# Two softmax attentions: scores from two fp32r passes over stacked parts of q and k

**Profiler page.** The page is one execution under the profiler, slowest core; times in us unless marked ns, Lnnn a source line. Parts: engine busy times, 40 slices in busy tenths (PEclk is TensorE's granted clock), DMA queues, the critical chain, the costliest instruction groups (busy, mean ns, idle before and its releaser), DMA issues. The chain is left out here.

```text
span 2826.7 us, 41904 instructions
## 1 busy us (share of the span) xinstructions
PE 2446.0 (87%) x13880; PEld 1683.2 (60%) x13880; DVE 1451.7 (51%) x4299; ACT 754.3 (27%) x1295; POOL 694.2 (25%) x891
## 2 busy tenths in 40 slices
PE   7999994786999999759489999999999748888885
PEld 3444444663656566547377888888888624444454
DVE  4565556336564747443553333333334666556556
ACT  2444442440101101234222222222222103233321
POOL 0000004223443545343211222222221001122210
PEclk8999995898999999869789999999999768898887
DMA  5920005223000000142400000000000000000000
GB/s 183 331 87 0 0 0 185 90 79 114 1 0 0 0 0 0 60 167 87 147 1 16 16 1 16 16 16 1 16 1 1 27 0 1 1 0 1 1 0 30
DMA packets 70437, 119.71 MB, mean 42 GB/s; under 512 B 4688, under 2 KB 61520, under 8 KB 68240
## 3 DMA queue, kind: packets, MB, share of 16 engines
q1 hardware_dynamic: 63472, 99.15, 10.9%
q0 software_dynamic: 6816, 18.69, 1.8%
HBM read 61.37 MB, written 56.44 MB: 42 GB/s over the span
## 5 line engine op out<-in xcount | busy, mean ns | idle before, releaser
L856 PE MATMUL banks<-back 32*128 32x512 f32 (+3 forms) x1088 | 351.7, 589 | 33.5 <-DVE back L866 31.6
L1720 PE MATMUL banks<-lin_parts 128*128 128x512 f32 x1152 | 308.1, 413 | 19.0 <-DVE lin_parts L1976 15.6
L1093 ACT ACTIVATE back<-banks 128x1024 f32<-128x1024 f32 (+3 forms) x256 | 219.1, 863 | 299.1 <-PE banks L977 298.9
L1911 DVE TENSOR_TENSOR lin_rows<-banks,back 128x512 f32<-128x512 f32 x128 | 88.5, 691 | 390.5 <-PE banks L1733 390.5
L977 PE MATMUL banks<-back 32*128 32x512 f32 (+3 forms) x1024 | 268.1, 568 | 5.7 <-ACT back L849 4.0
L1720 PEld LDWEIGHTS banks<-lin_parts 128*128 128x128 f32 x1152 | 213.4, 194 | 76.1 <-issue 31.5
L856 PEld LDWEIGHTS banks<-back 32*128 32x128 f32 x1088 | 140.9, 198 | 173.2 <-DVE back L866 82.1
L870 DVE TENSOR_REDUCE back<-banks 128x1 f32<-128x512 f32 x272 | 175.5, 685 | 101.5 <-PE banks L856 98.4
L2041 POOL TENSOR_TENSOR lin_rows<-lin_rows,back 128x256 f32<-128x256 f32 x112 | 82.7, 739 | 453.3 <-ACT back L1874 451.8
L1514 POOL TENSOR_TENSOR lin<-lin 128x512 f32<-128x512 f32 x80 | 101.5, 1269 | 243.2 <-DVE lin L1451 243.2
L1327 PE MATMUL banks<-xt,back 128*128 128x512 f32 x320 | 150.2, 614 | 10.1 <-PEq L407 10.1
(11 more groups left out here) (274 smaller groups left out, 4656.9 us busy)
## 6 DMA issues: line engine op xcount, KB each, us to landing
sorted_rows<-empty_tile SPq DMA_DIRECT2D x16, 2064.0 KB, 19.7
moe<-ffn SPq DMA_DIRECT2D x16, 768.0 KB, 5.1
moe<-sorted_rows SPq DMA_DIRECT2D x78, 129.0 KB, 2.1
moe<-results SPq DMA_DIRECT2D x16, 512.0 KB, 4.9
back<-p_raw SPq DMA_DIRECT2D x8, 1024.0 KB, 4.9
lin_late<-p_late SPq DMA_DIRECT2D x2, 2048.0 KB, 10.7
back<-p SPq DMA_DIRECT2D x1, 3600.0 KB, 17.0
back<-p SPq DMA_DIRECT2D x2, 1792.0 KB, 8.2
```

The source lines that it names most:

```text
L856: nc.tensor.matmul(bank[:, 0:n], qs[head_rows[j], hg, qi * P:(qi + 1) * P], ks[head_rows[j], hg, 0:n], start=True, stop=True).then_inc(D.f ...
L1093: nc.scalar.activation(pt[:, (kt % 2) * 2 + pair, :, q0:T], two[:, :, q0:T], ACT.Exp, scale=0.25).then_inc(A.free.s, 2)
L1720: mm = nc.tensor.matmul(bank[:], wp[:, a, m, kd, r * P:(r + 1) * P], xp[:, b, x, kd, :], start=((a, x, kd) == (0, 0, 0)), stop=((a, x, kd) ...
```

**Starting point.**

- time, median of 3 (lowest to highest): 2831.32 us (2829.17 to 2832.49)
- profiled execution: time, span: 2828.6 us, 2826.7 us
- busy over the span: PE, DVE, ACT, POOL: 87%, 51%, 27%, 25%
- three batches of the first attention, 142 to 426 us: PE, DVE, ACT, POOL busy: 280.06, 166.28, 123.57, 12.49 us
- the same stretch: granted TensorE clock: 1.00
- causal attention, 2343 to 2760 us: PE, DVE, ACT, POOL busy: 362.49, 240.01, 126.96, 86.22 us
- the same stretch: granted TensorE clock: 0.87

**Computes.**

```python
q = (x @ Wq.T).reshape(B, T, h, dh).transpose(0, 2, 1, 3)
k = (x @ Wk.T).reshape(B, T, h, dh).transpose(0, 2, 1, 3)
...
att = jnp.einsum('bhqd,bhkd->bhqk', q, k) / jnp.sqrt(jnp.float32(dh))
p = jax.nn.softmax(att, axis=-1)
out = jnp.einsum('bhqk,bhkd->bhqd', p, v)
return out.transpose(0, 2, 1, 3).reshape(B, T, D) @ Wo.T
...
tmp = jnp.einsum('bshd,hdl->bhsl', q, absorbed_k)
scores = jnp.einsum('bhsl,btl->bhst', tmp, c_kv) / np.sqrt(DH)
scores = jnp.where(mask[None, None], scores, -jnp.inf)
attn = jax.nn.softmax(scores, axis=-1)
```

**Modification.** q and k are projected with the weights of a head twice in its 32 rows. ScalarE copies them out in four steps instead of two, and GpSimd makes, in four products and sums, `qa` (q rounded to fp32r above, its remainder below), `ka` (k rounded, in both halves), `qb` (q rounded above; the negated maximum in two parts below) and `kb` (k's remainder above, ones below). A score matmul becomes two fp32r matmuls into one bank, `qa` by `ka` and `qb` by `kb`; the product of the two remainders is left out. VectorE splits the maximum in two with three instructions where there was one. The projections of a group move from the end of a group to its second key tile (the fourth in the causal attention's third group).

```diff
-    qs = sb("qs", [P, HG, T])
-    ks = sb("ks", [P, HG, T])
+    parts = c.carve(c.parts, 0)
+    qa = parts("qa", [P, HG, T], F32R)
+    qb = parts("qb", [P, HG, T], F32R)
+    ka = parts("ka", [P, HG, T], F32R)
+    kb = parts("kb", [P, HG, T], F32R)
+    signed = parts("signed", [P, T], F32R)
+    max_hi = parts("max_hi", [P, NT, HJ], F32R)
+    q_low = sb("q_low", [P, T])
+    k_up = sb("k_up", [P, T])
+    k_hi = sb("k_hi", [P, T])
...
-    def keep_qk(act, it, hg):
+    def keep_qk(act, it, hg, k, first=False):
+        if not (first and k == 1):
+            act.wait_ge(c.qk_parts.s, c.qk_parts.at(it, k - 1))
         act.wait_ge(A.full.s, A.may_read(it, 2))
-        nc.scalar.activation(qs[:, hg, :], A.read("q", hg)[:], ACT.Identity)
-        nc.scalar.activation(ks[:, hg, :], A.read("k", hg)[:], ACT.Identity, bias=ones_row)\
-            .then_inc(A.free.s, 2)
+        q, key = A.read("q", hg), A.read("k", hg)
+        nc.scalar.activation(signed[:], q[:], ACT.Identity, scale=plus_minus)
+        nc.scalar.activation(q_low[:], q[:], ACT.Identity, scale=lower).then_inc(c.q_taken.s, 1)
+        nc.scalar.activation(ka[:, hg, :], key[:], ACT.Identity)
+        nc.scalar.activation(k_up[:], key[:], ACT.Identity, bias=ones_rows, scale=upper).then_inc(A.free.s, 2)
+
+    def split_qk(pool, it, hg, k):
+        pool.wait_ge(c.q_taken.s, c.q_taken.at(it, k))
+        nc.gpsimd.tensor_tensor(qa[:, hg, :], q_low[:], signed.bitcast(F32), ALU.add)
+        nc.gpsimd.tensor_tensor(qb[:, hg, :], signed.bitcast(F32), upper.to_broadcast([P, T]), ALU.mult)
+        pool.wait_ge(A.free.s, A.released(it, "k", hg))
+        nc.gpsimd.tensor_tensor(k_hi[:], ka[:, hg, :].bitcast(F32), upper.to_broadcast([P, T]), ALU.mult)\
+            .then_inc(c.k_masked.s, 1)
+        pool.wait_ge(c.k_masked.s, c.k_masked.at(it, k))
+        nc.gpsimd.tensor_tensor(kb[:, hg, :], k_up[:], k_hi[:], ALU.subtract).then_inc(c.qk_parts.s, 1)
 
     def scores(pe, it, hg, qi, j):
         n = (qi + 1) * P if causal else T
         pe.wait_ge(D.free.s, D.may_fill(it))
         bank = D.fill("max", hg, qi, j)
-        nc.tensor.matmul(bank[:, 0:n], qs[head_rows[j], hg, qi * P:(qi + 1) * P], ks[head_rows[j], hg, 0:n],
-                         start=True, stop=True).then_inc(D.full.s, 1)
+        mine = slice(qi * P, (qi + 1) * P)
+        nc.tensor.matmul(bank[:, 0:n], qa[head_rows[j], hg, mine], ka[head_rows[j], hg, 0:n], start=True, stop=False)
+        nc.tensor.matmul(bank[:, 0:n], qb[head_rows[j], hg, mine], kb[head_rows[j], hg, 0:n],
+                         start=False, stop=True).then_inc(D.full.s, 1)
...
-    def negate_max(dve, it, hg):
+    def negate_max(dve, it, hg, ve):
         dve.wait_ge(D.free.s, D.released(it, "max", hg, tiles[-1], MAX_ORDER[-1]))
-        nc.vector.tensor_scalar(slots[:, :, :, 0], mx, -1.0, None, ALU.mult).then_inc(c.max_ready.s, 1)
+        ve.link(nc.vector.tensor_scalar(max_hi[:], mx, -1.0, None, ALU.mult))
+        nc.vector.tensor_copy(slots[:, :, :, DH], max_hi.bitcast(F32))
+        nc.vector.scalar_tensor_tensor(out=slots[:, :, :, DH + 1], in0=mx, scalar=-1.0, in1=max_hi.bitcast(F32),
+                                       op0=ALU.mult, op1=ALU.subtract).then_inc(c.max_ready.s, 1)
...
-        nc.vector.tensor_tensor(qs[:, hg, :], qs[:, hg, :], bank[:], ALU.add).then_inc(D.free.s, 1)
+        nc.vector.tensor_tensor(qb[:, hg, :], qb[:, hg, :].bitcast(F32), bank[:], ALU.add).then_inc(D.free.s, 1)
...
-            pe.wait_ge(A.free.s, A.released(0, "k", 0))
+            pe.wait_ge(c.qk_parts.s, c.qk_parts.at(0, 1))
...
+    def qk_at(hg):
+        return NT - 1 if causal and hg == 2 else 1
...
-                        mm = nc.tensor.matmul(bank[:, q0:T], ks[head_rows[j], hg, kt * P:(kt + 1) * P],
-                                              qs[head_rows[j], hg, q0:T], start=True, stop=True)
+                        keys = slice(kt * P, (kt + 1) * P)
+                        nc.tensor.matmul(bank[:, q0:T], ka[head_rows[j], hg, keys], qa[head_rows[j], hg, q0:T],
+                                         start=True, stop=False)
+                        mm = nc.tensor.matmul(bank[:, q0:T], kb[head_rows[j], hg, keys], qb[head_rows[j], hg, q0:T],
+                                              start=False, stop=True)
                     mm.then_inc(A.full.s, 2)
...
+                    if hg == 1 and kt == NT - 1:
+                        turn_xn(nc, c, pe, it)
                     if hg == 2 and kt == 0:
-                        turn_xn(nc, c, pe, it)
-                    if hg == 2 and kt == 1:
                         pe.wait_ge(D.free.s, D.released(it, "xt", 1))
                         w.project_latent(pe, it)
-                    if hg == 2 and kt == NT - 1:
+                    if hg == 2 and kt == 2:
                         w.turn_latent(pe, it)
+                    if kt == qk_at(hg):
+                        qk(pe, it, (hg + 2) % HG)
...
-                        if hg and kt == 0:
-                            pe.wait_ge(A.free.s, A.released(it, "k", after))
+                        if kt == 0:
+                            pe.wait_ge(c.qk_parts.s, c.qk_parts.at(it, hg))
...
-                    qk(pe, it, (hg + 2) % HG)
                     turn_max(pe, it, after, hg + 1)
                     values(hg, NT - 1)
...
-                    keep_qk(act, it, (hg + 2) % HG)
+                        if kt == qk_at(hg):
+                            keep_qk(act, it, (hg + 2) % HG, hg + 1)
...
+                            if kt == qk_at(hg):
+                                split_qk(pool, it, (hg + 2) % HG, hg + 1)
+                    else:
+                        if hg:
+                            spread(hg - 1)
+                        split_qk(pool, it, (hg + 2) % HG, hg + 1)
                 spread(HG - 1)
 
...
-    return [rows(pad_heads(t(g["L1_attn_b_W_q"]), 2)), rows(wuk), rows(t(g["L1_attn_b_Wd_kv"])), wuv,
+    return [rows(twice(t(g["L1_attn_b_W_q"]))), rows(wuk), rows(t(g["L1_attn_b_Wd_kv"])), wuv,
...
+def twice(w_t):
+
+    return pad_heads(w_t, 0) + pad_heads(w_t, DH)
...
+        "plus_minus": np.where(p % HP < DH, 1.0, -1.0).astype(f).reshape(P, 1),
+        "lower": (p % HP >= DH).astype(f).reshape(P, 1), "upper": (p % HP < DH).astype(f).reshape(P, 1),
+        "ones_rows": ((p % HP >= DH) & (p % HP < DH + 2)).astype(f).reshape(P, 1), "first_slot": first_slot,
```

More of the change, by code:

```diff
@@ L832, in softmax_attention @@
     first_slot = c.small[:, c.at["first_slot"]:c.at["first_slot"] + HJ]
-    ones_row = c.small[:, c.at["ones_row"]:c.at["ones_row"] + 1]
+    plus_minus, lower, upper, ones_rows = (c.small[:, c.at[n]:c.at[n] + 1]
+                                           for n in ("plus_minus", "lower", "upper", "ones_rows"))
     A, D, O = c.A, c.D, c.O
@@ L887, in put_max @@
         bank = D.read("turn", hg)
-        nc.vector.tensor_tensor(qs[:, hg, :], qs[:, hg, :], bank[:], ALU.add).then_inc(D.free.s, 1)
+        nc.vector.tensor_tensor(qb[:, hg, :], qb[:, hg, :].bitcast(F32), bank[:], ALU.add).then_inc(D.free.s, 1)
     A.open(4)
     D.open(w.extra_uses + max_uses, whole=False)
-    c.first_step.open(w.links)
+    c.first_step.open(w.links + 1)
     c.max_ready.open(1)
+    c.q_taken.open(2)
+    c.k_masked.open(2)
+    c.qk_parts.open(2)
     if causal:
@@ L917, in _ @@
             act.wait_ge(c.s_small.s, 16)
-            keep_qk(act, 0, 0)
-            keep_qk(act, 0, 1)
+            keep_qk(act, 0, 0, 1, first=True)
+            keep_qk(act, 0, 1, 2, first=True)
         @block.vector
@@ L930, in _ @@
                     maximum(dve, 0, 0, qi, j)
-            negate_max(dve, 0, 0)
+            negate_max(dve, 0, 0, c.first_step)
             put_max(dve, 0, 0)
@@ L941, in _ @@
             nc.gpsimd.memset(v[:, :, :, 0:1], 1.0).then_inc(c.set_up.s, 1)
+            split_qk(pool, 0, 0, 1)
+            split_qk(pool, 0, 1, 2)
         @block.sync
@@ L945, in _ @@
             loads(sp)
-    for k in (A, D, c.first_step, c.max_ready):
+    for k in (A, D, c.first_step, c.max_ready, c.q_taken, c.k_masked, c.qk_parts):
         k.close(1)
@@ L958, in softmax_attention @@
     c.max_ready.open(HG)
+    c.q_taken.open(HG)
+    c.k_masked.open(HG)
+    c.qk_parts.open(HG)
     c.os_ready.open(HG)
@@ L962, in softmax_attention @@
         c.kt_ready.open(1)
-    c.ve.open(LN_LINKS + w.links)
+    c.ve.open(LN_LINKS + w.links + HG)
+    def qk_at(hg):
+        return NT - 1 if causal and hg == 2 else 1
     with nc.Block() as block:
@@ L1064, in _ @@
                 pe.wait_ge(D.free.s, D.released(it, "reciprocals", HG - 2))
-                pe.wait_ge(A.free.s, A.released(it, "k", 1))
+                pe.wait_ge(A.free.s, A.released(it, "s", HG - 1, NT - 1, HJ - 1))
                 for i in range(NT):
@@ L1120, in beside @@
                         normalise(hg - 1)
+                    if hg == 1 and kt == NT - 1:
+                        keep_xt(nc, c, dve, it)
                     if hg == 2 and kt == 0:
```

(34 more changed lines are left out.)

**Effect.** Slower: a run takes 5.2% more time than it did.

The changed kernel takes 2979.17 us (median; 2975.05 to 2982.78), against 2831.9 us for the kernel before beside it: a ratio of 1.0521, with a 95% interval of 1.0502 to 1.0539. It is 147 us slower, where 36 us faster was forecast. The profiled execution has a span of 2980.8 us.

The account below looks back on a forecast made before the run. The prediction took the round trip of bank, scores and maximum between TensorE and VectorE to set the pace. Its terms, -42 + 8 - 24 + 16 + 6 = -36 us, gave 2795 us, range 2755 to 2835.

Parts of the forecast that it names:

- Shorter passes shorten the round trip: First attention: two fp32r passes for two fp32 ones shorten each round trip by about 0.43 us; -42 us for 16 groups.
- The same in the causal attention: Causal attention: shorter passes give less because scores are shorter there, about -1.5 us a group, -24 us.
- Copies, VectorE's steps and the projections' new place: First attention: added VectorE steps +0.5 us, stall at the projections +1 us a group, with earlier turning cancelled; +8 us.
- maxima that are turned earlier: First attention, group end: the projections no longer hold up the turning of the maxima; -1 us a group.
- The clock in the first attention: First attention: the prediction's sum held no term for a change of TensorE's clock.
- GpSimd's four steps: Causal attention: four products, 1.04 us each, stand ahead of the masks and slow VectorE; +1 us a group, +16 us.
- filling the first group: Start of each attention: filling its first group costs +3 us, charged twice.
- The prediction's own way to a slower kernel: GpSimd's stall in full, +67 us in causal attention, half the first attention's gain: 2867 us; chance of slower 0.11.

**Why the prediction was wrong.**

The main cause: the change pays for two shorter passes with work around them that costs far more than they give. With the fp32r passes alone in the kernel before, the time was 2810 us, 23 us better than before. Adding ScalarE's four copies instead of two and VectorE's three steps on the maximum instead of one, with the projections where they had been, made it 2873 us (+67 us by the ratios). Moving the projections into the middle of a group made it 2897 us (+19 us). Making the parts of q and k with GpSimd's four steps, which is then the whole change, made it 2979 us (+85 us). The sum, -23 + 67 + 19 + 85 = +148 us, is the measured +147 us by construction, since each number is the step from one kernel to the next. In another order the shares differ: with fp32 passes put back into the changed kernel it took 2990 us, so there the fp32r passes are worth about 10 us, hardly clear of the noise, and not 23.

Point by point:

- *Shorter passes shorten the round trip: -42 us in the first attention.* Right, in the mechanism too. With the fp32r passes alone the first attention ended 39.0 us earlier (392.2 instead of 431.2 us), and VectorE's maxima waited 38.0 us in three batches instead of 61.9.
- *The same in the causal attention: -24 us.* Wrong in sign, and this was a step that the prediction never looked at: the clock. There the array had already been at a mean clock of 0.87; with the fp32r passes alone it fell to 0.72, with TensorE's matmuls waiting only 0.7 us for masks and 7.9 us more for VectorE's maxima, and a batch took 102.7 us instead of 99.2, about +14 us over four batches. Matmuls that the swap does not touch pay for it: those of the values went from a mean of 508 ns to 630, the projections of q from 799 to 1062. The Trainium skill, "TensorE: Matmul & The Clock Gate", Part 1, says that the clock has two levels and that a busy array is what lifts it. On the levels the traces agree: in a batch of the causal attention of the kernel before, the clock is 0.50 from 2455 to 2471 us and 1.00 from 2475 to 2503, and 0.87 in the 4 us between is a mean over both. On what lifts it they show less: there TensorE had been busy 1.71 of the 4 us before the fall, but with the fp32r passes alone it was busy 4.00 of 4 us from 2448 to 2452 and the clock still fell, to 0.51 in the next 4 us.
- *Copies, VectorE's steps and the projections' new place: +8 us in the first attention, nothing in the causal one.* This is the step that failed most, together with the step on GpSimd below. Measured by the runs: +67 us for the copies, the steps and the signal that the parts are ready, and +19 us for the place, over both attentions. The prediction allowed 0.5 us a group for VectorE's two added steps and 1 us for the projections' new place with ScalarE's four copies, and took 1 us off for maxima that are turned earlier. The copies stand between the projections and the next group's scores: with the projections at the group's end, four copies and the signal put the next score matmul 2.77 us behind the projections instead of 1.40 in the first attention and 1.78 in the mean of the causal one, which makes 24 of the 50 us by which seven batches were longer than with the fp32r passes alone. For VectorE's third step on the maximum TensorE shows no wait there. In the changed kernel it does, for the turning of the maxima is no earlier in effect: the projections had covered VectorE's last maxima, and without them TensorE idled for that third step, 22.0 us in three batches of the first attention, where the kernel before shows no such wait of its matmuls. In mid-group the same projections starve VectorE, which sat 3.81 us behind them in one group.
- *The clock in the first attention: nothing in the sum.* This term was missing. Two successive batches of one and the same kernel (fp32r passes, four copies, no GpSimd steps, projections at the group's end) took 99.2 us at a clock of 0.88 and 92.2 us at 0.98. The first attention of the changed kernel ran at 0.91, that of the kernel before at 1.00. How much of the 147 us is clock and how much is waiting was not separated by any run.
- *GpSimd's four steps: +16 us in the causal attention, nothing in the first.* The mechanism was named, that they stand ahead of the masks and slow VectorE; the size was missed: 85 us in all; by batches about 58 us in the causal attention (125.0 instead of 110.4 us, four times) and 9 us in the first, where the first batch also ended 15.4 us later against 2.2 us for a later batch: filling the first group, priced at 3 us, is dearer too. The prediction's own way to a slower kernel charged the steps' full 4.2 us a group there, +67 us, and gave being slower at all a chance of 0.11; that term was near the truth, though its total of 2867 us stayed 112 us short. They take 4.60 us a group. They hold up the masks behind them (in the causal attention TensorE waited 37.2 us for masks and 16.4 us for the parts, against 0.7 us for masks before and 5.1 us without the four steps), and they slow VectorE beside them: normalising steps of 428 ns took 784 ns in the mean, and VectorE was busy 14 us longer in the causal attention with the same instructions. With the steps moved behind the masks the wait for masks fell to 4.9 us, that for VectorE's third step rose from 18.9 to 35.2 us, and the kernel still took 2955 us, so the order in the queue is about 20 us of the 85. The Trainium skill, "SBUF — State Buffer", section "SBUF: two separate sides", says that VectorE and GpSimd share a port pair, which one of them holds for a whole instruction while the other blocks, where VectorE's instruction runs in a two-port mode or has two inputs in SBUF. The slower steps beside GpSimd's agree with that, but no run here separated the port from other causes.
- *The rival reading after the result, that the halved passes cost the clock and thereby the time,* fell: with fp32 passes put back into the changed kernel the clock rose from 0.67 to 0.79 in the causal attention and the kernel took 2990 us, no better. With every fp32r pass done twice the clock was 0.70 and the kernel took 3041 us.

Of the 183 us between forecast and result, about 43 lie in the passes (-23 instead of -66 us), 78 in the copies, steps and place (+86 instead of +8) and 63 in GpSimd's steps and the filling of the first groups (+85 instead of +22). What stays open: the half or so of the 67 us that does not stand between the projections and the next scores; and what makes up the part of GpSimd's 85 us that is neither the order of its queue nor VectorE's longer steps.

**What to carry to other kernels.**

Price the preparation of a cheaper operand with what the trace shows of the queue that it enters: which in-order engine gets it, what stands behind it there (here masks and the next group's parts), and what the step that you move had been covering where it stood. When engines pass banks to one another, put the swap alone and its preparation alone into separate kernels first; here the swap alone was worth 23 us, and the preparation alone, with fp32 passes, made the kernel 158 us slower. If TensorE's clock is below full in the stage before, look at it before you count on shorter matmuls there.

**What the runs showed of the hardware that was not expected.**

In the causal attention the same number of matmuls, each a shorter pass, made the stage slower: the clock went from 0.87 to 0.72 and a batch from 99.2 to 102.7 us, while in the first attention, at a clock of 0.99 to 1.00, the same swap took a batch from 96.1 to 87.3 us. Within the changed kernel's surroundings fp32 passes and pairs of fp32r passes cost nearly the same, 2990 and 2979 us.

In the changed kernel GpSimd's sum or difference of two 512-column fp32 tiles took 1.26 to 1.31 us in the mean, a product with one column broadcast 1.03 to 1.04 us.
